# Expert tiles of 128 rows instead of 256, with layer 2 half a tile behind layer 1 of the next tile

## The edit

T becomes 128. Layer 2 of a tile is issued in four pieces: two at the end of its own tile, two between the pieces of layer 1 of the next tile, also across the border between experts. Every expert gets at least two tiles. The weight split of expert e+2 is done two quarters in the first and two in the second tile of expert e. The filler rows are written with one DMA per expert in place of three.

```diff
-    T = 256
+    T = 128
-    MAXT = 48
+    MAXT = 96
+    FILL_ROWS = SEQ + T
...
-                        for n in range(0, SEQ + T, T):
-                            sp.dma_start(gathered[bass.ds(at + n, T), :].rearrange("(p j) c -> p j c", j=TS),
-                                         filler[:, :, :]).then_inc(S["filled"], 16)
+                        sp.dma_start(gathered[bass.ds(at, FILL_ROWS), :].rearrange("(j p) c -> p j c", p=P),
+                                     filler[:, :, :].to_broadcast([P, FILL_ROWS // P, RW]))\
+                            .then_inc(S["filled"], 16)
...
+            def relu_pair(e, g, q):
+                act.wait_ge(S["hm_lo"], g * (KF // 2) + q + 1)
+                act.wait_ge(S["l1_ps"], g * (KF // 2) + q + 1)
+                for c in (2 * q, 2 * q + 1):
+                    act.activation(hf[:, c, :], bank[q][:, (c % 2) * T:(c % 2 + 1) * T], ACT.Relu,
+                                   bias=b1c[:, e * KF + c:e * KF + c + 1], scale=1 / WS)\
+                        .then_inc(S["hf_done"], 1)
+            def tile(e, g):
+                for q in range(KF // 2 - 1):
+                    relu_pair(e, g, q)
+                act.wait_ge(S["l1_ps"], (g + 1) * (KF // 2))
+                xmT_hi(g + 1)
+                relu_pair(e, g, KF // 2 - 1)
             def expert(e, first, n):
...
+                tile(e, first)
+                if e + 2 < NE:
+                    act.wait_ge(S["y_ps"], first + 1)
+                    w_split(e + 2, range(WQ // 2))
+                with act.Fori(1, n) as t:
+                    tile(e, act.snap(first + t))
                     if e + 2 < NE:
+                        with act.If(t == 1):
+                            w_split(e + 2, range(WQ // 2, WQ))
                             if e + 3 < NE:
                                 w_next(e + 3)
...
-            do2(dve.tensor_scalar(nt[:, :], nt[:, :], 1.0, None, ALU.max))
+            do2(dve.tensor_scalar(nt[:, :], nt[:, :], 2.0, None, ALU.max))
...
+            def split_pair(g, q):
+                dve.wait_ge(S["hf_done"], (g + 1) * KF + 2 * q + 2)
+                pair = hf[:, 2 * q:2 * q + 2, :]
+                dve.tensor_copy(hm[:, 0, 2 * q:2 * q + 2, :], pair).then_inc(S["hm_hi"], 1)
+                dve.wait_ge(S["hm_hi"], g * (KF // 2) + q + 1)
+                dve.tensor_tensor(hm[:, 1, 2 * q:2 * q + 2, :], pair, hm[:, 0, 2 * q:2 * q + 2, :],
+                                  ALU.subtract).then_inc(S["hm_lo"], 1)
+            def rows_out(n_done):
+                dve.wait_ge(S["b2w_done"], n_done)
+                dve.wait_ge(S["rows_added"], n_done)
+                dve.wait_ge(S["y_ps"], n_done + 1)
+                dve.scalar_tensor_tensor(out=y_w[:, 0, :], in0=bank[4][:, 0:D], scalar=wcur[:, 0:1],
+                                         in1=b2w[:, 0, :], op0=ALU.mult, op1=ALU.add).then_inc(S["yw_done"], 1)
+            def tile(g, follows):
+                split_pair(g, 0)
+                if follows:
+                    rows_out(g)
+                for q in range(1, KF // 2 - 1):
+                    split_pair(g, q)
+                xmT_lo(g + 1)
+                split_pair(g, KF // 2 - 1)
             def expert(e, first, n):
...
+                tile(first, e > 0)
+                if e + 2 < NE:
+                    w_split(e + 2, range(WQ // 2))
+                with dve.Fori(1, n) as t:
+                    tile(dve.snap(first + t), True)
                     if e + 2 < NE:
+                        with dve.If(t == 1):
+                            w_split(e + 2, range(WQ // 2, WQ))
...
+            def layer2(e, g1, q):
+                if q == 0:
+                    pe.wait_ge(S["yw_done"], g1)
+                pe.wait_ge(S["hm_lo"], g1 * (KF // 2) + q + 1)
+                for c in (2 * q, 2 * q + 1):
+                    mm = three(pe, bank[4][:, 0:D], (hm[:, 0, c, :], hm[:, 1, c, :]),
+                               (w2(e, 0, c), w2(e, 1, c)), c == 0, c == KF - 1)
+                if q == KF // 2 - 1:
+                    mm.then_inc(S["y_ps"], 1)
+            def tile(e, g, before_e):
+                layer1(e, g, 0)
+                if before_e is not None:
+                    layer2(before_e, g, 2)
+                layer1(e, g, 1)
+                if before_e is not None:
+                    layer2(before_e, g, 3)
+                layer1(e, g, 2)
+                turn_m(g + 1)
+                layer1(e, g, 3)
+                layer2(e, g + 1, 0)
+                layer2(e, g + 1, 1)
```

More of the change, by code:

```diff
@@ L51, in adaln_kernel @@
     TOKENS = NB * SEQ
-    T = 256
+    T = 128
     TS = T // P
     REGION = TOKENS + T
-    MAXT = 48
-    assert 2 * TOKENS // T + NE < MAXT and KF * T == SUB * INNER
+    MAXT = 96
+    FILL_ROWS = SEQ + T
+    assert 2 * TOKENS // T + 2 * NE < MAXT and TS == 1
     C_ID, C_W, RW = D, D + 1, D + 8
@@ L199, in adaln_kernel @@
         xmT = sb("xmT", [P, 2, KD, T], F16)
-        hf = r_sb[:, :, :].rearrange("p j (a t) -> p (j a) t", t=T)
-        hm = hnT[:, :, :, :].rearrange("p h k (a t) -> p h (k a) t", t=T)
+        hf = r_sb[:, 0:KF * T // INNER, :].rearrange("p j (a t) -> p (j a) t", t=T)
+        hm = hnT[:, :, 0:KF * T // SEQ, :].rearrange("p h k (a t) -> p h (k a) t", t=T)
         meta = sb("meta", [P, TS, 2])
@@ L304, in experts @@
                 first = eng.value_load(tab_g0[0:1, e:e + 1], min_val=0, max_val=MAXT - 2)
-                n = eng.value_load(tab_nt[0:1, e:e + 1], min_val=1, max_val=MAXT - 2)
+                n = eng.value_load(tab_nt[0:1, e:e + 1], min_val=2, max_val=MAXT - 2)
                 expert(e, first, n)
@@ L506, in route_last @@
                 pool.wait_ge(S["payload_copy"], 1)
-                pool.wait_ge(S["filled"], 16 * NE * (SEQ // T + 1))
+                pool.wait_ge(S["filled"], 16 * NE)
                 scatter(b, 0, h2x_last)
@@ L661, in mixer_weights_hi, with w_split @@
                 split_hi(bias_hi[:, INNER:], bank[4][0:64, D:2 * D])
-            def w_split(e):
+            def w_split(e, quarters=range(WQ)):
                 act.wait_ge(S["w_loaded"], (e + 1) * 32)
-                for q in range(WQ):
+                for q in quarters:
                     c = slice(q * (WE // WQ), (q + 1) * (WE // WQ))
@@ L768, in xmT_hi @@
                 act.wait_ge(S["xmT_ps"], g + 2)
-                act.activation(xmT[:, 0, :, :].rearrange("p k t -> p (k t)"), bank[6][:, :], ACT.Copy)\
+                act.activation(xmT[:, 0, :, :].rearrange("p k t -> p (k t)"), bank[6][:, 0:KD * T], ACT.Copy)\
                     .then_inc(S["xmT_hi"], 1)
-            act.nop().then_inc(S["hf_done"], 1)
+            act.nop().then_inc(S["hf_done"], KF)
             act.wait_ge(S["tables_ready"], 1)
             xmT_hi(0)
-            def expert(e, first, n):
[L777 to L787, removed]
+            def relu_pair(e, g, q):
[5 more added lines that the diff above has]
+                        .then_inc(S["hf_done"], 1)
@@ L788, in expert @@
                     if e + 2 < NE:
-                        with act.If(t == 0):
-                            act.wait_ge(S["y_ps"], first + 1)
-                            w_split(e + 2)
+                        with act.If(t == 1):
+                            w_split(e + 2, range(WQ // 2, WQ))
                             if e + 3 < NE:
@@ L1186, in xmT_lo @@
                 dve.wait_ge(S["xmT_hi"], g + 1)
-                dve.tensor_tensor(xmT[:, 1, :, :].rearrange("p k t -> p (k t)"), bank[6][:, :],
+                dve.tensor_tensor(xmT[:, 1, :, :].rearrange("p k t -> p (k t)"), bank[6][:, 0:KD * T],
                                   xmT[:, 0, :, :].rearrange("p k t -> p (k t)"), ALU.subtract)\
                     .then_inc(S["xmT_lo"], 1)
-            dve.nop().then_inc(S["hm_lo"], 1)
+            dve.nop().then_inc(S["hm_lo"], KF // 2)
             dve.nop().then_inc(S["yw_done"], 1)
@@ L1193, in _ @@
             xmT_lo(0)
-            def expert(e, first, n):
[L1196 to L1205, removed]
-                    if e + 2 < NE:
[L1207 to L1216, removed]
@@ L1218, in _ @@
             experts(dve, expert)
+            total = dve.value_load(tab_g0[0:1, NE:NE + 1], min_val=1, max_val=MAXT - 2)
+            rows_out(total)
             def stats(b):
@@ L1525, in _, with w1, w2, layer1 @@
             turn_m(0)
+            def w1(e, hl, k, c):
+                o = k * FF + c * P
+                return split_of[e % 3][:, hl, o:o + P]
+            def w2(e, hl, c):
+                o = KD * FF + c * D
+                return split_of[e % 3][:, hl, o:o + D]
+            def layer1(e, g, q):
+                if q == 0:
+                    pe.wait_ge(S["xmT_lo"], g + 1)
+                pe.wait_ge(S["hf_done"], g * KF + 2 * q + 2)
+                for c in (2 * q, 2 * q + 1):
+                    for k in range(KD):
+                        mm = three(pe, bank[q][:, (c % 2) * T:(c % 2 + 1) * T],
```

(9 more changed lines are left out.)

## What the kernel has to compute

```python
h = _layernorm(x) * (1 + cb) + sb
logits = einsum('bsd,ed->bse', h, Wr) + br          # 8 experts
top_v, top_i = top_k(logits, 2)                     # 2 experts per token: 8192 rows in all
w = softmax(top_v)
# expert e: relu(h @ W1[e].T + b1[e]) @ W2[e].T + b2[e]     256 -> 1024 -> 256
x = x + gb * _layernorm(h + weighted sum of the two experts, gamma, beta)
```

## Where the time went without the edit

| | value |
|---|---|
| granted TensorE clock, mean of the span | 0.927 |
| PE busy, whole span | 783.0 us (82%) |
| DVE / ACT / POOL busy, whole span | 586.4 / 373.3 / 428.5 us |
| 478 to 540 us: PE busy, clock | 41.04 us of 62, 0.80 |
| 600 to 650 us: PE, matmuls, clock | 50.00 us of 50, 461, 1.00 |
| 600 to 650 us: DVE / ACT / POOL busy | 31.27 / 17.17 / 24.21 us |
| 750 to 800 us: PE, matmuls | 50.00 us of 50, 460 |
| 900 to 925 us: PE busy | 3.35 us of 25 |

### Profiler output for the unedited kernel

One profiled execution on the slowest core, in us unless ns is written; L12 is line 12 of the kernel. 1 busy time (PEld: TensorE's weight loads), 2 busy tenths in 40 slices (PEclk: granted clock), 3 DMA queues, 4 the chain that ended last, 5 costly groups with the idle time before them and its releaser, 6 DMA issues.

```text
span 956.0 us, 19744 instructions
## 1 busy us (share of the span) xinstructions
PE 783.0 (82%) x6876; PEld 617.4 (65%) x6876; DVE 586.4 (61%) x1378; ACT 373.3 (39%) x712; POOL 428.5 (45%) x485
## 2 busy tenths in 40 slices
PE   5789897898989797956219998999999999999700
PEld 3556564565647474724208887999888998889700
DVE  6645556666665757564617686666775666756574
ACT  4242434435353445242105353333443333433342
POOL 2200246544545455565452534554444555444533
PEclk9999998999999999978559999999999999999955
DMA  7310132422222222225833345233453233232486
GB/s 228 112 35 1 50 103 97 156 63 72 83 72 77 78 66 68 62 73 191 318 78 110 57 124 140 44 50 49 122 141 56 44 50 50 46 50 50 81 242 116
DMA packets 76955, 88.65 MB, mean 93 GB/s; under 512 B 18328, under 2 KB 65704, under 8 KB 76784
## 3 DMA queue, kind: packets, MB, share of 16 engines
q1 hardware_dynamic: 52848, 50.87, 17.3%
q0 software_dynamic: 14880, 22.55, 13.5%
q10 hardware_dynamic: 9184, 14.68, 4.6%
HBM read 50.36 MB, written 37.72 MB: 92 GB/s over the span
## 4 chain that ended last, share of the span: by engine, by line
PE 62%; DVE 15%; DMA 6%; issue 5%; POOL 4%; ACT 3%; SPq 2%; DVEq 1%; ACTq 1%; POOLq 0%
PE bank L268 19%; PE bank L270 18%; PE bank L269 18%; DMA front_pool<-in_x 4%; DVE weight_pool L1059 2%; DVE newton_inner L835 2%; PE bank L1384 2%; POOL expert_lists L484 2%; PE bank L1519 1%; DMA weight_pool<-in_W2T 1%; PE bank L1374 1%; PE bank L1309 1%; DVE fin_st L1224 1%; SPq L327 1%; PE bank L1333 1%
## 5 line engine op out<-in xcount | busy, mean ns | idle before, releaser
L784 ACT ACTIVATE r_sb<-bank,b1c 128x256 f32<-128x256 f32 x288 | 119.4, 473 | 236.7 <-PE bank L270 232.3
L583 POOL DMA_INDIRECT moe_sum<-y_w,idcur x72 | 117.9, 1637 | 181.0 <-DVE y_w L1214 161.5
L1201 DVE CAST hnT<-r_sb 128x512 f16<-128x512 f32 x144 | 84.0, 583 | 60.4 <-ACT r_sb L784 55.0
L268 PE MATMUL bank<-xmT,weight_pool 128*128 128x256 f16 x400 | 109.8, 275 | 2.1 <-DVE xmT L1187 1.6
L269 PE MATMUL bank<-xmT,weight_pool 128*128 128x256 f16 x400 | 109.8, 274 | 0.0
L270 PE MATMUL bank<-xmT,weight_pool 128*128 128x256 f16 x400 | 109.8, 274 | 0.0
L268 PE MATMUL bank<-weight_pool,hnT 128*128 128x256 f16 x400 | 109.1, 273 | 0.5 <-DVE hnT L1203 0.5
L270 PE MATMUL bank<-weight_pool,hnT 128*128 128x256 f16 x400 | 109.0, 273 | 0.0
L269 PE MATMUL bank<-weight_pool,hnT 128*128 128x256 f16 x400 | 109.0, 273 | 0.0
L1203 DVE TENSOR_TENSOR hnT<-r_sb,hnT 128x512 f16<-128x512 f32 x144 | 103.3, 717 | 5.0
L268 PE MATMUL bank<-conv_w,hT 128*128 128x128 f16 x512 | 88.7, 220 | 7.0 <-DVE hT L883 7.0
(11 more groups left out here) (265 smaller groups left out, 2179.7 us busy)
## 6 DMA issues: line engine op xcount, KB each, us to landing
xm<-expert_lists SPq DMA_DIRECT2D x37, 256.0 KB, 3.0
front_pool<-in_x SPq DMA_DIRECT2D x16, 512.0 KB, 3.8
weight_pool<-in_W1T ACTq DMA_DIRECT2D x7, 1024.0 KB, 4.9
weight_pool<-in_W2T ACTq DMA_DIRECT2D x7, 1024.0 KB, 8.6
expert_lists<-filler SPq DMA_DIRECT2D x24, 264.0 KB, 2.9
out_x<-x1p SPq DMA_DIRECT2D x8, 512.0 KB, 3.4
moe_sum<-h2x SPq DMA_DIRECT2D x7, 512.0 KB, 2.9
rt_row<-modulation_rows SPq DMA_DIRECT2D x8, 384.0 KB, 4.4
```

The lines of the kernel that those rows point to most:

```text
L268: pe.matmul(ps, sh, mh, start=first, stop=False)
L583: pool.indirect_dma_start(out=moe_acc, out_offset=bass.IndirectOffsetOnAxis(ap=idcur[:, j:j + 1], axis=0), in_=y_w[:, j, :], in_offset=Non ...
L784: act.activation(hf[:, c, :], bank[c // 2][:, (c % 2) * T:(c % 2 + 1) * T], ACT.Relu, bias=b1c[:, e * KF + c:e * KF + c + 1], scale=1 / WS)\
L1201: dve.tensor_copy(hm[:, 0, 2 * q:2 * q + 2, :], pair).then_inc(S["hm_hi"], 1)
```

## Forecast, written ahead of the run

TensorE was taken to bound the expert stage. Its saving of 17 us and 2 us for tail and fillers, less 7 us for the add's loop and 5 us for VectorE's splits, gave -7 us: 949 us, range 930 to 970 us.

## On the chip

The edit cost 14.8% of the run time.

The changed kernel took 1103.3 us (median of 4 runs, 1091.25 to 1109.55) against 958.11 us for the kernel before. It is slower by about 145 us. The ratio is 1.148, with a 95% interval from 1.142 to 1.154; it leaves out the run of 1109.55 us, which fell in a slower state of the chip. The profiled execution is the fastest of the four, 1091.25 us.

The account below looks back on a forecast made before the run.

Parts of the forecast that it names:

- The strongest way to a slower kernel is that the add's loop takes 6 us: Expert stage: two adds can no longer overlap, so 68 tiles at 6.0 us make 408 us, the kernel about 972 us.
- That loop was sized well, at 5.5 us: Loop from y_w through the add in HBM: about 5.5 us a tile, as long as TensorE's tile, with no slack.
- The smaller moving tile costs TensorE almost nothing: TensorE's 128-column matmuls in the expert stage: 0.056 us each, as in the convolution, making 5.5 us a tile.
- 68 tiles: Expert stage: estimated number of tiles of 128 rows, against 36 tiles before, as halving the tile should halve the padding.
- TensorE's own saving: TensorE in the expert stage: 374 us for 68 tiles against 391 us before, 17 us less.
- 7 us given back by the add's loop near weight loads: Loop through the add in HBM, without slack when a weight load slows the add: 0.1 us a tile allowed, 7 us.
- 5 us by the weight splits: VectorE in twelve tiles with half a weight split: work over 5.5 us, about 0.4 us lost in each, 5 us.
- my -2 for the tail and the filler rows: Shorter tail (one indirect add, not two) and fewer filler transfers: may save another 2 us.

## Review

### Why the prediction was wrong

**The main cause.** I forecast 949 us, 7 us less than before; the change cost 145 us. The engine that issues the loads runs its program in order: rows of tile g, a wait until the ids of tile g-1 have been copied, the ids of tile g, then the rows of tile g+1. The ids of tile g-1 are copied when the add of tile g-2 has landed in HBM. So the rows of tile g+1 can't be fetched before that add has landed. With layer 2 half a tile behind, the add comes half a tile later too, while TensorE asks for the rows at the same place. This closed a loop around two tiles. A turn followed in the trace took 15.8 us: 1.3 us from `y_w` to the start of the add, 3.9 us for it to land, 1.5 us through the ids' copy and the queue, 2.1 us for the rows to load, and 6.9 us on TensorE until the next `y_w` but one. Over the whole stage a tile took 7.75 us on average, where TensorE by itself takes 5.5, and TensorE waited 111.5 us for rows inside the stage. Giving each tile its own slot for the ids, so that this wait goes, and leaving the rest as changed, brought the kernel to 973.8 us: 129.5 of the 145 us.

**The step that failed: "The strongest way to a slower kernel is that the add's loop takes 6 us".** The waits that hang on the landed add were incomplete: the sum and its worst case put the queue's wait at nothing, without a reason. I followed the add only to the next `y_w` on VectorE and GpSimd. That loop was sized well, at 5.5 us. With slots the steady tile took 5.53 us and the ids' copy came 4.17 us after an add's start. The same landed add releases a second thing, the queue that loads the next rows, and that path was in the code: a wait for the ids in front of the load. The profile before did not show it as a cost: a tile took 10.85 us there, and from 520 to 900 us TensorE waited 0.5 us for rows.

**"The smaller moving tile costs TensorE almost nothing": right.** With slots, TensorE ran 674 matmuls in 50 us without a gap, 5.5 us a tile at 74 matmuls. That is what I took from the 0.056 us of the convolution's matmuls.

**68 tiles: two too few.** There were 70, 11 us more at 5.5 us each. One comes from the new floor of two tiles per expert: with tiles of 128 rows and the old floor of one there were 69. So TensorE's own saving comes to 391 - 70 x 5.52 = 5 us and not 17 us.

**7 us given back by the add's loop near weight loads, 5 us by the weight splits: the first mis-sized, and its mechanism mostly another.** Without the weight loads of experts 3 to 7 the kernel with slots fell by 17.4 us, to 956.4 us. In its trace the late adds, which I had counted, account for some 2 us of TensorE's waits. About 8 us came after the five issues of a load: ScalarE issues it, after a wait for VectorE's last piece of the split, and the relus of the next tile stood behind both; another 3 us came where ScalarE waited for weights to land. The sum had no term for ScalarE. Leaving out the splits too took off 6.9 us more, near my 5 us. The terms -5 for TensorE, +17.4, +6.9 and my -2 for the tail and the filler rows make +17 us, and the kernel with slots stood 16.6 us above the one before. The -2 was not measured by a run; in the traces the stage started 1.0 us earlier and the time behind its last matmul was 0.6 us shorter. That the sum comes so close is in part luck, since the kernel before had loads and splits as well and what they cost there was not measured.

**What each part did.** Tiles of 128 rows alone took 1020.4 us, and 978.6 us with slots. So the small tile already ran into the wait, and the rest of the change (layer 2 half a tile late, the weight split in halves, the filler rows) made it three times as dear: the slots took off 41.8 us there and 129.5 us here. This rest cost 82.9 us with the single slot, and saved 4.8 us without. How these divide between the three was not tried one by one; that it is the lag is argued from the loop.

**The clock.** TensorE's granted clock was 0.93 over the stage of the changed kernel and 0.99 with slots; TensorE was busy for 429 us in the one and 398 us in the other, with the same 5180 matmuls. After a wait of 7.07 us for rows the granted clock was 0.50, the 1.2 GHz level, and the 256-column matmuls came every 0.21 us; at 2.4 GHz they come every 0.109 us. So up to 31 of the 129.5 us came as slower matmuls. With the waits gone the clock came back too, so I take it for an effect of them; it was not tried by itself. The Trainium skill, "TensorE: Matmul & The Clock Gate", section "What's actually happening", says that "the default state is throttled, and activity releases the throttle"; the two stages agree.

### What to carry to other kernels

When a tile is halved, every loop whose time doesn't shrink with it has to be walked again: list what a landed transfer releases, on every engine, and what stands behind each wait in an in-order program. A load that nobody waits for at 10.85 us a tile can pace the kernel at 5.5 us, so keep loads that run ahead in front of any wait for late work, or give their companions buffers of their own. The same holds for an engine that computes and also issues loads: with a tile of 5.5 us the relus behind a load's issue had no slack left. Delaying an output by half a tile is free only if nothing that feeds the next tiles hangs on that output.

### What the runs showed of the hardware

An indirect add of 128 rows of 1 KB took, in the rows at hand, as long whether or not another ran just ahead of it: 4.2 us from the start of the second of two to the ids' copy before, 4.17 us for a single one with slots. Two in a row took 6.1 us from the start of the first, so halving the tile did not halve this time.

Beside a load of 2 MB, issued by ScalarE, such an add took longer: 5.62 us in place of 4.17 us. The DMA engines' time in use was 0.37 over the stage, but 0.94 from 720 to 728 us, when this add ran. The Trainium skill, "DMA: Bandwidth & Descriptors", section "Issuing engines are not separate DMA queues", says that transfers of different issuers run on the same 16 DMA engines and interleave; the slower add agrees.
